# Queries and keys of twelve tiles turned by DMA transposes, with late inputs spread over SyncE's order

## The chip, the cores and the metric

The kernel runs on one core of one Trainium2 chip. The metric is the device time of one execution in microseconds (us), lower is better. The engines are TensorE (PE), VectorE (DVE), ScalarE (ACT), GpSimd (POOL) and SyncE (SP), which here only issues DMAs; each works through its own list of instructions in order and waits on semaphores.

## What is computed

```python
# x: (4, 512, 256) bf16; 16 query heads, 4 key/value heads, head width 16
q, k, v = x @ Wq + bq, x @ Wk + bk, x @ Wv + bv
q = q * cos + rotate_half(q) * sin          # the same for k
attn = einsum('bikgd,bjkd->bkgij', q, k) * 16 ** -0.5     # causal
p = softmax(attn)                            # in float32, then bf16
h = layernorm(x + (p @ v) @ Wo)
# int8 quantization of every token, int8 weight
qh, in_scale = per_token_quant_int8(h)
f = (qh @ weight.T) * in_scale * w_scale + bias          # to float16
out = layernorm(h + f)
```

The 2,048 tokens are 16 tiles of 128 tokens, four tiles for each of the four batches.

## The kernel before

**Tiles and steps.** A step is a letter and a number. For a tile, P projects 128 tokens to queries, keys and values (three matmuls; L756, L759), p copies them from PSUM to `qkv` (ACT, L493), R applies the rotation on GpSimd (L416 to L430; tiles 0 and 1 on VectorE) and leaves `roped`, a ring of two slots, with 1,024 columns: four blocks of 128 for queries, four for keys. T turns the eight blocks on TensorE (`transpose`, eight matmuls, L771) into the PSUM bank `side_ps`, and t copies them to `qkA` (ACT, L497, 128x1024). A slot of `roped` is free again when T of its tile is done.

F steps (176 "fronts", L790 and L791) multiply queries by keys only to find the row maxima, which X steps reduce on VectorE (L606, out of a ring of three banks). K (GpSimd, L440), G (TensorE, L796) and f (ACT, L501) make `peakT` of a tile's maxima, and g (SP, L370) moves it by two DMAs of 4 KB into spare rows of `qkA`. So the maximum is subtracted inside the score product. k (SP, L363) is four DMAs of 16 KB that lay a tile's keys into `kD`, a ring of three slots that first had to be filled with a constant (`own`, 512 KB each): with it the causal mask of the diagonal comes out of the score product too.

S steps (160 scores; L730, on the diagonal L727) wait for g and k of the tile. E takes the exponential (ACT, L487), W multiplies by the values (L748) and sums up in `mix_ps`. n copies the sums of tiles 0 to 12 to `mixs` (ACT, L518), a ring of two; r and N divide (DVE L614, POOL L435).

**Dense part.** Pairs of tiles (`DENSE`) pass U, M (output projection and residual `xres`), statistics, quantization (B, Q, q), D (transpose), L (int8 product), H, Z, Y and O, the store (SP, L378). The last three groups do nearly all of it on VectorE.

**What sets the order.** `ORDER` is a table, written out, with one list of steps per engine. All inputs but the weights and the table are issued by SP ahead of its list (L338 to L352), in this order: the first tokens of `xT`, the bias, more of `xT`, a `kD` slot, the rest of `xT` (768 KB), two more `kD` slots, `wo`, `w8`, `wsc`, `bfc` twice, and `xres` (1 MB, rows of 512 bytes). A step on SP blocks every later one until its semaphore has come and its DMAs are issued.

Of the kernel before, what the change touches and what calls it, by code (L numbers as in the profile page):

```python
# [4 lines left out]
BATCH, SEQ, HID = 4, 512, 256  # L5
# [30 lines left out]
PROB_RING = 8  # L36
DENSE = [(0, 1,), (2, 3,), (4, 5,), (6, 7,), (8, 9,), (10, 11,), (12, 13,), (14,), (15,)]
# [8 lines left out]
FOLD = True  # L46
OWN_RING = 3
# [20 lines left out]
def reduces():  # L68

    out, k = [], 0  # L70
    while k < len(FRONTS):
# [18 lines left out]
        P0 P1 P2 T0 P3 T1 F0 F1 F2 F3 F4 F5 T2 F6 F7 F8 F9 P4 F10 F11 G0 F12 P5 F13 F14 F15 T3 F16 F17 S0 F18 T4 F19 F20 S1 W0  # L90
        F21 F22 G1 F23 S2 P6 F24 F25 S3 W1 F26 T5 W2 W3 F27 F28 F29 S4 S5 F30 P7 F31 S6 F32 F33 S7 G2 F34 W4 S8 F35 S9 W5 T6
        W6 F36 F37 W7 W8 S10 S11 F38 T7 S12 F39 W9 F40 F41 S13 S14 W10 W11 F42 P8 F43 F44 S15 S16 F45 P9 F46 S17 F47 F48 P10
        F49 W12 W13 S18 S19 F50 W14 G3 W15 F51 S20 F52 F53 S21 W16 W17 S22 U0 F54 S23 F55 F56 M0 S24 F57 S25 W18 F58 G4 W19
        S26 W20 F59 S27 W21 W22 W23 S28 F60 F61 S29 F62 T8 W24 S30 F63 F64 F65 W25 W26 S31 G5 F66 W27 W28 S32 W29 F67 F68 S33
        F69 S34 F70 P11 F71 S35 F72 S36 W30 F73 S37 F74 S38 W31 W32 S39 W33 W34 S40 W35 F75 F76 F77 W36 S41 W37 W38 S42 F78 G6
        S43 W39 F79 S44 F80 F81 S45 W40 W41 F82 S46 T9 W42 D0 S47 F83 F84 S48 W43 F85 L0 S49 T10 W44 F86 S50 W45 S51 W46 F87
        W47 W48 U1 F88 S52 F89 W49 S53 F90 F91 W50 W51 S54 F92 S55 T11 F93 F94 F95 S56 M1 G7 S57 W52 W53 F96 W54 S58 F97 S59
        F98 W55 S60 W56 F99 S61 W57 W58 F100 F101 S62 W59 W60 F102 P12 F103 S63 F104 S64 W61 W62 G8 U2 F105 F106 W63 S65 P13
        F107 S66 S67 F108 F109 M2 S68 W64 W65 S69 G9 F110 W66 S70 F111 W67 S71 F112 F113 S72 F114 S73 P14 F115 S74 F116 S75
        F117 P15 W68 F118 S76 W69 W70 S77 D1 F119 S78 W71 F120 F121 W72 S79 S80 F122 T12 W73 S81 W74 W75 L1 F123 S82 T13 W76  # L100
        F124 S83 W77 F125 W78 W79 S84 F126 T14 W80 S85 F127 F128 W81 W82 S86 F129 F130 W83 G10 S87 D2 F131 S88 T15 S89 F132
        W84 F133 W85 S90 F134 S91 F135 W86 F136 L2 S92 G11 F137 S93 W87 W88 S94 F138 W89 S95 U3 S96 W90 W91 F139 S97 F140 M3
        S98 F141 S99 W92 W93 F142 S100 F143 W94 S101 W95 W96 W97 S102 W98 F144 G12 S103 S104 W99 F145 W100 F146 W101 S105 S106
        F147 U4 F148 F149 W102 W103 S107 F150 S108 M4 S109 W104 W105 W106 W107 S110 F151 F152 S111 W108 W109 F153 S112 F154
        W110 S113 F155 S114 F156 F157 F158 S115 G13 W111 D3 S116 F159 W112 W113 S117 F160 S118 L3 S119 F161 W114 S120 W115
# [31 lines left out]
    """,
    "sync": """
        k0 g0 k1 k2 g1 g2 g3 g4 k3 k4 g5 k5 k6 k7 g6 g7 g8 k8 k9 g9 k10 g10 k11 k12 g11 k13 O0 g12 g13 k14 k15 O1 g14 g15 O2
        O3 O4 O5 O6 O7 O8  # L140
# [53 lines left out]
def build(nc, x, xT, wqkv_in, bqkv_in, Wo, wT, w_scale, bias, table, out, own=None):  # L194
# [5 lines left out]
    with ctx:  # L200
# [42 lines left out]
        rden = sb("rden", [128, 2, HEADS], fp32)  # L243
# [19 lines left out]
        mixs = sb("mixs", [128, 2, HEADS * VA], fp32)  # L263
# [18 lines left out]
        def sems(*names):  # L282
            return [sem(name) for name in names]

        table_in, weights_in, bias_in, wo_in, dense_in, xres_in = sems(
            "table_in", "weights_in", "bias_in", "wo_in", "dense_in", "xres_in")
# [10 lines left out]
        x1_ok, x1v_ok, amax_ok, qsc_ok, qrec_ok = sems("x1_ok", "x1v_ok", "amax_ok", "qsc_ok", "qrec_ok")  # L297
        ratio_ok, ratiov_ok, q8_ok = sems("ratio_ok", "ratiov_ok", "q8_ok")
# [31 lines left out]

        slow_tiles = sum(len(DENSE[p]) for p in range(len(DENSE)) if p not in FAST)
# [4 lines left out]
        def _(sp):  # L336
# [4 lines left out]
            for n in range(OWN_RING if FOLD else 0):  # L341
                sp.dma_start(kD[:, n, :, :, :].rearrange("p g t c -> p (g t c)"), own).then_inc(own_in[n], 16)
                if n == 0:
                    sp.dma_start(xt[:, :, SEQ:], xT[:, :, SEQ:]).then_inc(xt_in[2], 16)
            if not FOLD:
                sp.dma_start(xt[:, :, SEQ:], xT[:, :, SEQ:]).then_inc(xt_in[2], 16)
            sp.dma_start(wo[:, :, :], Wo.rearrange("(c p) d -> p c d", p=128)).then_inc(wo_in, 16)
            sp.dma_start(w8[:, :, :], wT.rearrange("(c p) d -> p c d", p=128)).then_inc(dense_in, 16)
            sp.dma_start(wsc[:, :], w_scale.rearrange("d a -> a d").broadcast_to([128, HID])).then_inc(dense_in, 16)
            for m in range(2):  # L350
                sp.dma_start(bfc[:, m, :], bias.rearrange("(a d) -> a d", a=1).broadcast_to([128, HID])).then_inc(dense_in, 16)
            sp.dma_start(xres[:, :, :], x.rearrange("(s p) d -> p s d", p=128)).then_inc(xres_in, 16)  # L352
# [29 lines left out]
        def _(pool):  # L382
# [21 lines left out]
            for kind, u in steps("gpsimd"):  # L404
                if kind == "R":
# [19 lines left out]
                    if u >= 2:  # L425
                        pool.wait_ge(side_full, side_at("T", u - 2) + 1)
# [439 lines left out]
```

## Time and profile before

| | us |
|---|---|
| two timed executions | 160.81 and 162.35, median 161.58 |
| the profiled execution, whole | 163.83 |
| its span, from first to last instruction | 162.0 |
| PE, DVE, ACT, POOL busy in the span | 138.8, 136.5, 124.4, 92.8 |

The profile is of a single execution; its span is 1.8 us shorter than its time, and its time 2.25 us over the median. The chain of waits follows the work back from the last instruction, so it names what an earlier end would have needed. Idle time is told with the releaser, the instruction whose semaphore ended it.

### The profile page before, as it was taken

What the parts mean: (1) busy time and instruction counts of PE and PEld (TensorE: products, weight loads), DVE (VectorE), ACT (ScalarE), POOL (GpSimd) and SP (SyncE); (2) the same over time, 40 slices, a digit from 0 to 9 for tenths busy, and PEclk for the clock granted to TensorE, in tenths of its full rate; (3) what the DMA queues carried; (4) which work ended last, traced back from release to release, by engine and by line L of the source; (5) the groups of instructions that cost most, each with busy time, mean ns of one, the idle gap of its engine ahead of it and who ended that gap; (6) DMA issues with size and microseconds to landing.
All of it is one profiled execution on the core that took longest, in us unless ns stands there. A gap on an engine that the chain in (4) does not pass through costs nothing.

```text
span 162.0 us, 4898 instructions
## 1 busy us (share of the span) xinstructions
PE 138.8 (86%) x1704; PEld 91.1 (56%) x1704; DVE 136.5 (84%) x335; ACT 124.4 (77%) x244; POOL 92.8 (57%) x204
## 2 busy tenths in 40 slices
PE   6799839999999999799999999999999888893310
PEld 6155426584677576667656867667677455471000
DVE  3419836989898899799899999999999799899893
ACT  3245436999899989799999999999999798992000
POOL 1056750842269763074259996994947914094892
PEclk9999996999999999999999999999999999999555
DMA  4999611000000011000010000002001101000035
GB/s 151 318 373 136 194 22 22 2 6 0 6 2 20 18 24 21 18 0 2 6 28 14 16 6 18 18 8 81 4 16 24 67 4 67 0 6 0 0 129 194
DMA packets 11017, 8.28 MB, mean 51 GB/s; under 512 B 6385, under 2 KB 9842, under 8 KB 10994
## 3 DMA queue, kind: packets, MB, share of 16 engines
q1 hardware_dynamic: 10706, 7.54, 16.8%
q10 hardware_dynamic: 288, 0.43, 0.8%
q8 instruction: 14, 0.23, 0.6%
q14 instruction: 9, 0.07, 0.2%
HBM read 4.69 MB, written 2.10 MB: 42 GB/s over the span
## 4 chain that ended last, share of the span: by engine, by line
PE 61%; DVE 13%; SPq 8%; DMA 7%; ACT 4%; issue 4%; POOLq 0%; POOL 0%; ACTq 0%; DVEq 0%
PE front_ps L790 17%; PE score_ps L730 11%; SPq L363 7%; PE score_ps L727 7%; PE mix_ps L748 7%; PE side_ps L771 4%; PE side_ps L756 3%; DVE nmax L606 3%; DMA xt<-in_xT 2%; DMA kD<-qkA 2%; DVE stat L560 2%; PE side_ps L759 2%; DMA qkA<-peakT 2%; PE front_ps L791 2%; PE dense_ps L829 2%
## 5 line engine op out<-in xcount | busy, mean ns | idle before, releaser
L606 DVE TENSOR_REDUCE nmax<-front_ps 128x1 f32<-128x320 f32 (+21 forms) x137 | 88.4, 678 | 13.9 <-PE front_ps L791 12.4
L487 ACT ACTIVATE prob<-score_ps 128x512 bf16<-128x512 f32 x160 | 89.2, 601 | 9.2 <-PE score_ps L727 4.5
L790 PE MATMUL front_ps<-qkA 128*128 128x384 bf16 (+9 forms) x176 | 53.9, 339 | 1.1 <-DVE nmax L606 0.8
L730 PE MATMUL score_ps<-qkA 128*128 128x512 bf16 x96 | 35.3, 380 | 2.5 <-DMA qkA<-peakT 1.6
L791 PE MATMUL front_ps<-tab 128*128 128x32 bf16 (+2 forms) x176 | 32.8, 188 | 0.0
L748 PE MATMUL mix_ps<-qkv,prob 128*128 128x17 bf16 x640 | 32.0, 171 | 0.6 <-ACT prob L487 0.4
L748 PEld LDWEIGHTS mix_ps<-qkv,prob 128*128 128x128 bf16 x640 | 26.8, 96 | 7.1 <-ACT prob L487 1.0
L727 PE MATMUL score_ps<-qkA,kD 128*128 128x128 bf16 x256 | 24.6, 221 | 3.1 <-DMA kD<-qkA 2.6
L790 PEld LDWEIGHTS front_ps<-qkA 128*128 128x128 bf16 x176 | 17.3, 98 | 11.1 <-issue 5.2
L416 POOL TENSOR_TENSOR rot<-qkv,tab 128x320 bf16<-128x320 bf16 x14 | 10.4, 744 | 16.9 <-ACT qkv L493 16.9
L727 PEld LDWEIGHTS score_ps<-qkA,kD 128*128 128x128 bf16 x256 | 15.3, 98 | 7.2 <-DMA qkA<-peakT 2.8
L791 PEld LDWEIGHTS front_ps<-tab 128*128 128x128 bf16 x176 | 17.3, 99 | 3.5
L497 ACT ACTIVATE qkA<-side_ps 128x1024 bf16<-128x1024 bf16 x16 | 16.5, 1034 | 3.6 <-PE side_ps L771 3.4
L435 POOL TENSOR_TENSOR att<-mixs,rden 128x256 bf16<-128x256 f32 x13 | 8.1, 624 | 10.0 <-DVE rden L614 10.0
L730 PEld LDWEIGHTS score_ps<-qkA 128*128 128x128 bf16 x96 | 8.9, 96 | 8.9 <-ACT prob L487 5.9
L398 POOL TENSOR_TENSOR rstd<-vare,mhalf 128x2 f32<-128x2 f32 (+1 forms) x18 | 12.1, 670 | 0.6
L420 POOL TENSOR_TENSOR rot<-qkv,tab 128x160 bf16<-128x160 bf16 x28 | 12.1, 454 | 0.0
L394 POOL TENSOR_TENSOR vare<-mom,epsc 128x2 f32<-128x2 f32 (+1 forms) x18 | 3.5, 197 | 14.2 <-DVE mom L564 14.1
L771 PE MATMUL side_ps<-tab,roped 128*128 128x128 bf16 x128 | 10.6, 230 | 0.0
L493 ACT ACTIVATE qkv<-side_ps 128x384 bf16<-128x384 f32 x13 | 6.4, 492 | 5.1 <-PE side_ps L759 5.1
L440 POOL TENSOR_TENSOR nmax<-nmax 128x16 bf16<-128x16 f32 x16 | 3.5, 218 | 10.5 <-DVE nmax L606 10.5
L430 POOL TENSOR_TENSOR roped<-rot 128x256 bf16<-128x256 bf16 x14 | 9.3, 667 | 0.0
(73 smaller groups left out, 190.1 us busy)
## 6 DMA issues: line engine op xcount, KB each, us to landing
out<-fo SPq DMA_DIRECT2D x7, 256.0 KB, 2.2
kD<-in_own SPq DMA_DIRECT2D x3, 512.0 KB, 7.0
kD<-qkA SPq DMA_DIRECT2D x64, 16.0 KB, 1.9
xt<-in_xT SPq DMA_DIRECT2D x1, 768.0 KB, 6.3
qkA<-peakT SPq DMA_DIRECT2D x32, 4.0 KB
xt<-in_xT SPq DMA_DIRECT2D x2, 128.0 KB, 3.9
bfc<-in_bias SPq DMA_DIRECT2D x2, 128.0 KB, 9.3
out<-fo SPq DMA_DIRECT2D x2, 128.0 KB, 2.0
```

The source lines that it names most:

```text
L363: sp.dma_start(kD[rows, u % OWN_RING, g, :, :], qkA[rows, n, GH + g, TOK * i:TOK * (i + 1)].unsqueeze(1).broadcast_to([DH, SUBS, TOK]))\
L398: pool.tensor_tensor(root[:, part], var_eps[:, part], mhalf[:, two], ALU.pow).then_inc(rooted, len(ms))
L420: pool.tensor_tensor(r2[:, :, :, to], a[:, :, :, of], sinr[:, i:i + 1, to].unsqueeze(1).broadcast_to([128, GROUPS, GH + 1, DH // 2]), ALU. ...
L487: act.activation(prob[:, u % PROB_RING, :].rearrange("p (h t c) -> p t h c", h=GH, c=SUB), score_ps[u % SCORE_RING][:, :].rearrange("p (t ...
L497: act.activation(qkA[:, u // TILES, :, TOK * (u % TILES):TOK * (u % TILES + 1)], side_half.rearrange("p (b c) -> p b c", c=TOK), ACT.Copy) ...
L606: dve.tensor_reduce(to, src, AX.X, ALU.max, negate=True).then_inc(max_ok, 1)
L727: mm = pe.matmul(score_ps[u % SCORE_RING][:, TOK * t:TOK * (t + 1)], kD[:, tile % OWN_RING, g, t, :], qkA[:, n, t, TOK * i:TOK * (i + 1)], ...
L730: mm = pe.matmul(score_ps[u % SCORE_RING][:, :].rearrange("p (t c) -> p t c", c=TOK), qkA[:, n, GH + g, TOK * j:TOK * (j + 1)], qkA[:, n, ...
L748: mm = pe.matmul(mixed[:, GH * g + h, :], pr[:, h, :], qkv[:, tile - tile % TILES + j, g, VAT:VAT + VA], start=(j == 0 and g == 0 and h == ...
L771: mm = pe.transpose(to, roped[:, u % 2, e * TOK:(e + 1) * TOK], ident)
L790: pe.matmul(bank, queries, qkA[:, n, GH + g:GH + g + fit, 0:wide], start=True, stop=False)
L791: mm = pe.matmul(bank[:, :, wide - SUB:wide], sel, tri.unsqueeze(1).broadcast_to([128, fit, SUB]), start=False, stop=True)
```

## The change

Twelve of the sixteen T steps leave TensorE and their t steps leave ScalarE. A new T step on SP issues five DMA transposes for a tile: one for the keys (128 rows by 512 columns of `roped`) and four for the queries (32 rows by 512 columns each), all straight into `qkA`. The fronts and k steps of those tiles, and GpSimd before it writes a slot of `roped` again, now wait until the DMAs have landed (`turned_in`). The loads that SP issued ahead of its list, but for the first five, become C steps in it: C0 and C1 fill the `kD` slots 1 and 2, C2 loads `w8` and `wo`, C3 `wsc` and `bfc`, C4 to C7 `xres` of a batch each. `mixs` and `rden` become rings of four, so n of tile u waits for the division of tile u-4 (before: u-2). All five lists are written anew. (`POOL_AMAX` is false and its code does nothing.)

```diff
+SUMS_RING = 4
+DMA_TURNS = (4, 5, 6, 7, 8, 9, 10, 11, 12, 13, 14, 15, )
+POOL_AMAX = False
...
     "sync": """
-        k0 g0 k1 k2 g1 g2 g3 g4 k3 k4 g5 k5 k6 k7 g6 g7 g8 k8 k9 g9 k10 g10 k11 k12 g11 k13 O0 g12 g13 k14 k15 O1 g14 g15 O2
...
+        C0 C1 k0 k1 g0 k2 g1 C2 C3 T4 g2 T5 k3 T6 g3 C4 k4 T7 g4 T8 g5 k5 T9 g6 k6 T10 C5 g7 k7 T11 k8 T12 g8 g9 k9 T13 g10
+        k10 C6 T14 g11 O0 k11 T15 k12 O1 g12 g13 C7 k13 g14 k14 g15 k15 O2 O3 O4 O5 O6 O7 O8
...
+        def wait_turned(eng, u):
+            if u in DMA_TURNS:
+                eng.wait_ge(turned_in[u % 2], 16 * (SUBS + 1) * sum(v % 2 == u % 2 for v in DMA_TURNS if v <= u))
+            else:
+                eng.wait_ge(side_free, side_at("T", u) + 1)
+
+        def wait_unroped(eng, u):
+            if u in DMA_TURNS:
+                wait_turned(eng, u)
+            else:
+                eng.wait_ge(side_full, side_at("T", u) + 1)
...
+                elif kind == "T":
+                    n, i = u // TILES, u % TILES
+                    sp.wait_ge(roped_set, 6 if FOLD else 4)
+                    wait_roped(sp, u)
+                    sp.dma_start_transpose(out=qkA[:, n, GH:, TOK * i:TOK * (i + 1)], in_=roped[:, u % 2, GH * TOK:BLOCKS * TOK])\
+                        .then_inc(turned_in[u % 2], 16)
+                    for t in range(SUBS):
+                        sp.dma_start_transpose(out=qkA[:, n, t, TOK * i:TOK * (i + 1)].rearrange("p (h c) -> p h c", c=SUB),
+                                               in_=roped[SUB * t:SUB * (t + 1), u % 2, 0:GH * TOK])\
+                            .then_inc(turned_in[u % 2], 16)
...
+                elif kind == "C":
+                    if u < 2:
+                        if FOLD:
+                            sp.dma_start(kD[:, u + 1, :, :, :].rearrange("p g t c -> p (g t c)"), own).then_inc(own_in[u + 1], 16)
+                    elif u == 2:
+                        sp.dma_start(w8[:, :, :], wT.rearrange("(c p) d -> p c d", p=128)).then_inc(w8_in, 16)
+                        sp.dma_start(wo[:, :, :], Wo.rearrange("(c p) d -> p c d", p=128)).then_inc(wo_in, 16)
...
+                    else:
+                        n = u - 4
+                        sp.dma_start(xres[:, TILES * n:TILES * (n + 1), :],
+                                     x[SEQ * n:SEQ * (n + 1), :].rearrange("(s p) d -> p s d", p=128)).then_inc(xres_in[n], 16)
...
-                        pool.wait_ge(side_full, side_at("T", u - 2) + 1)
+                        wait_unroped(pool, u - 2)
...
-                    need(act, att_ok, u - 1)
-                    act.activation(mixs[:, u % 2, :], mix_ps[:, 0:HEADS * VA], ACT.Copy).then_inc(mixed_ok, 1)
+                    need(act, att_ok, u + 1 - SUMS_RING)
+                    act.activation(mixs[:, u % SUMS_RING, :], mix_ps[:, 0:HEADS * VA], ACT.Copy).then_inc(mixed_ok, 1)
...
-                    pe.wait_ge(side_free, side_at("T", tile) + 1)
+                    wait_turned(pe, tile)
```

SP's list of before, from its fifth load to g2 (names: `own`, `wo`, `w`, `wsc`, `bfc`, `xres` are inputs, `kD<-qkA` is a k step, `qkA<-peakT` a g step):

```order
L344 DMA xt<-in_xT 128x2x1536
L342 DMA kD<-in_own 128x2048 x2
L347 DMA wo<-in_Wo 128x2x256
L348 DMA w<-in_wT 128x2x64
L349 DMA wsc<-in_w_scale 128x256
L351 DMA bfc<-in_bias 128x256 x2
L352 DMA xres<-in_x 128x16x256
L363 DMA kD<-qkA 16x4x128 x4
L370 DMA qkA<-peakT 4x4x128 x2
```

The same stretch now, up to T4:

```order
L368 DMA xt<-in_xT 128x2x1536
L402 DMA kD<-in_own 128x2048 x2
L379 DMA kD<-qkA 16x4x128 x8
L396 DMA qkA<-peakT 4x4x128 x2
L379 DMA kD<-qkA 16x4x128 x4
L396 DMA qkA<-peakT 4x4x128 x2
L404 DMA w<-in_wT 128x2x64
L405 DMA wo<-in_Wo 128x2x256
L407 DMA wsc<-in_w_scale 128x256
L409 DMA bfc<-in_bias 128x256 x2
```

Six loads, `xres` among them, stood ahead of k0 and g0; five of them now stand behind g1, and `xres` behind g3, g7, g11 and g13.

SP's list now, from g7 to g9, with k7, T11, k8 and T12 (the transposes stand where no SP step stood before):

```order
L396 DMA qkA<-peakT 4x4x128 x2
L379 DMA kD<-qkA 16x4x128 x4
L386 DMA_TRANSPOSE qkA<-roped 128x4x128
L389 DMA_TRANSPOSE qkA<-roped 128x4x32 x4
L379 DMA kD<-qkA 16x4x128 x4
L386 DMA_TRANSPOSE qkA<-roped 128x4x128
L389 DMA_TRANSPOSE qkA<-roped 128x4x32 x4
L396 DMA qkA<-peakT 4x4x128 x4
```

Between g7 and g8 there was nothing before; now 18 issues stand there, ten of them transposes.

GpSimd's list now, around R13 (`turned_in1` is the landing of T11, `att<-mixs` is N6):

```order
L459 TENSOR_TENSOR rot1<-qkv,tab 128x320 [waits side_free]
L463 TENSOR_TENSOR rot2<-qkv,tab 128x20x8 x2
L471 TENSOR_TENSOR roped<-rot1,rot2 128x4x16 [waits turned_in1,sin_ok,cos_ok]
L473 TENSOR_TENSOR roped<-rot1,rot2 128x4x4x16
L478 TENSOR_TENSOR att<-mixs,rden 128x256 [waits den_ok]
```

Before, the third of these rows waited for TensorE (`side_full`) and stood later in the program, next to R12; now a landing on SP's queue stands ahead of N6.

## Rows read from the trace of the kernel before

**Rows 1.** Busy time by stretch, all engines
```profile
core 0: us, PE busy (x) PEld busy (x) DVE busy (x) ACT busy (x) POOL busy (x), PEclk, DMA share, GB/s
0.00:24.00 24.00, 18.11 (x126) 10.23 (x127) 12.55 (x33) 9.29 (x15) 10.78 (x30) 0.99 0.72 201
24.00:138.00 114.00, 110.13 (x1460) 74.96 (x1459) 104.63 (x237) 106.53 (x214) 68.32 (x144) 0.99 0.08 19
138.00:162.00 24.00, 10.59 (x120) 5.86 (x120) 19.37 (x66) 8.55 (x17) 13.71 (x30) 0.75 0.16 56
```

**Rows 2.** VectorE's wait for fronts, 24 to 138 us (total, times, longest)
```profile
DVE nmax L606 <- PE front_ps L791: 6.0, 13, 1.0
```

**Rows 3.** Chain of waits, 17 to 23 us (start, us, what)
```profile
17.31 0.28 ACT peakT L501
17.59 0.27 SPq L363
...
19.21 3.58 DMA kD<-qkA
22.78 0.14 issue
22.92 0.38 PE score_ps L727 x4
```

**Rows 4.** SP's queue in order of time, 10 to 22 us
```profile
10.87 8.94 SPq L363 DMA_DIRECT2D kD<-qkA  x4
19.84 1.24 SPq L370 DMA_DIRECT2D qkA<-peakT  x2
```

**Rows 5.** Waits in total (waiter <- releaser: us, times, longest)
```profile
PE score_ps L727 <- DMA kD<-qkA: 2.6, 1, 2.6
PE score_ps L730 <- DMA qkA<-peakT: 1.6, 2, 0.8
SPq L370 <- ACT peakT L501: 46.8, 10, 9.5
```

**Rows 6.** DMA queue (packets, MB, share of 16 engines) and k issues (us to landing)
```profile
q1 hardware_dynamic: 10706, 7.54, 16.8%
...
kD<-qkA SPq DMA_DIRECT2D x64, 16.0 KB, 1.9
```

**Rows 7.** Busy time by stretch around the stall
```profile
20.00:23.00 3.00, 0.41 (x6) 0.23 (x5) 0.91 (x2) 0.66 (x1) 2.32 (x5) 1.00 0.15 30
24.00:25.00 1.00, 1.00 (x13) 0.83 (x12) 0.71 (x2) 1.00 (x1) 0.00 (x0) 0.50 0.09 18
28.00:29.00 1.00, 1.00 (x24) 0.93 (x22) 0.86 (x1) 0.76 (x2) 0.76 (x2) 1.00 0.02 4
```

**Rows 8.** Chain of waits, one T step
```profile
28.61 0.46 PE side_ps L771 x8
```

**Rows 9.** The group of t steps
```profile
L497 ACT ACTIVATE qkA<-side_ps 128x1024 bf16<-128x1024 bf16 x16 | 16.5, 1034 | 3.6 <-PE side_ps L771 3.4
```

**Rows 10.** Line of k steps on SP: ns least/median/most
```profile
L363 SPq DMA_DIRECT2D kD<-qkA x64: 585/595/6986, 10.9 to 124.0; - x64
```

**Rows 11.** ScalarE in order of time: f1, f8 and f12
```profile
26.00 0.27 ACT L501 ACTIVATE peakT<-side_ps 32x128 bf16<-32x128 bf16 x1 [0.37 <-PE side_ps L796]
...
78.25 0.25 ACT L501 ACTIVATE peakT<-side_ps 32x128 bf16<-32x128 bf16 x1
...
112.40 0.25 ACT L501 ACTIVATE peakT<-side_ps 32x128 bf16<-32x128 bf16 x1
```

**Rows 12.** TensorE in order of time: S80 and S120, each tile's first score
```profile
88.70 0.51 PE L727 MATMUL score_ps<-qkA,kD 128*128 128x128 bf16 x6
...
118.56 0.38 PE L727 MATMUL score_ps<-qkA,kD 128*128 128x128 bf16 x4
```

**Rows 13.** Chain of waits, in a run of twelve issues and g6 behind it
```profile
60.63 1.22 SPq L363
...
65.77 0.58 SPq L370
66.35 0.04 issue
66.39 1.65 DMA qkA<-peakT
```

More of the change, by code:

```diff
@@ L98 @@
[L98 to L105, printed above, removed]
@@ new lines @@
+        U2 S67 S68 S69 W64 F111 F112 W65 F113 G9 S70 S71 W66 W67 W68 M2 S72 F114 S73 F115 F116 W69 S74 W70 W71 W72 S75 F117
+        W73 S76 F118 S77 F119 W74 D1 F120 S78 F121 S79 W75 F122 W76 S80 W77 S81 W78 W79 G10 S82 F123 S83 F124 F125 W80 S84 W81
+        W82 F126 W83 S85 L1 F127 S86 F128 S87 S88 F129 W84 F130 W85 S89 W86 S90 U3 F131 W87 S91 W88 W89 S92 F132 F133 S93 F134
+        G11 D2 W90 F135 S94 W91 F136 F137 S95 L2 W92 S96 F138 F139 F140 S97 W93 S98 M3 S99 F141 F142 S100 S101 F143 W94 S102
@@ L283, in sems @@
             return [sem(name) for name in names]
-        table_in, weights_in, bias_in, wo_in, dense_in, xres_in = sems(
-            "table_in", "weights_in", "bias_in", "wo_in", "dense_in", "xres_in")
+        table_in, weights_in, bias_in, wo_in, w8_in, dense_in = sems(
+            "table_in", "weights_in", "bias_in", "wo_in", "w8_in", "dense_in")
+        xres_in = sems(*[f"xres_in{n}" for n in range(BATCH)])
         xt_in = [sem(f"xt_in{n}") for n in range(3)]
@@ L297, in build @@
         x1_ok, x1v_ok, amax_ok, qsc_ok, qrec_ok = sems("x1_ok", "x1v_ok", "amax_ok", "qsc_ok", "qrec_ok")
+        turned_in = sems("turned_in0", "turned_in1") if DMA_TURNS else []
+        amaxp_ok, qscp_ok = sems("amaxp_ok", "qscp_ok")
         ratio_ok, ratiov_ok, q8_ok = sems("ratio_ok", "ratiov_ok", "q8_ok")
@@ L340, in _ @@
             sp.dma_start(xt[:, :, 2 * TOK:SEQ], xT[:, :, 2 * TOK:SEQ]).then_inc(xt_in[1], 16)
[L341 to L352, printed above, removed]
+            if FOLD:
+                sp.dma_start(kD[:, 0, :, :, :].rearrange("p g t c -> p (g t c)"), own).then_inc(own_in[0], 16)
+            sp.dma_start(xt[:, :, SEQ:], xT[:, :, SEQ:]).then_inc(xt_in[2], 16)
             for kind, u in steps("sync"):
@@ L371, in _ @@
                                      peakT[a::2, u, :]).then_inc(peak_in[i], 16)
+                elif kind == "C":
+                    if u < 2:
+                        if FOLD:
+                            sp.dma_start(kD[:, u + 1, :, :, :].rearrange("p g t c -> p (g t c)"), own).then_inc(own_in[u + 1], 16)
+                    elif u == 2:
+                        sp.dma_start(w8[:, :, :], wT.rearrange("(c p) d -> p c d", p=128)).then_inc(w8_in, 16)
+                        sp.dma_start(wo[:, :, :], Wo.rearrange("(c p) d -> p c d", p=128)).then_inc(wo_in, 16)
+                    elif u == 3:
+                        sp.dma_start(wsc[:, :], w_scale.rearrange("d a -> a d").broadcast_to([128, HID])).then_inc(dense_in, 16)
+                        for m in range(2):
+                            sp.dma_start(bfc[:, m, :], bias.rearrange("(a d) -> a d", a=1).broadcast_to([128, HID]))\
+                                .then_inc(dense_in, 16)
+                    else:
+                        n = u - 4
+                        sp.dma_start(xres[:, TILES * n:TILES * (n + 1), :],
+                                     x[SEQ * n:SEQ * (n + 1), :].rearrange("(s p) d -> p s d", p=128)).then_inc(xres_in[n], 16)
                 elif kind == "O":
@@ L446, in _ @@
                     moments(u, mom, vare, nmean, rstd, shift, mom_ok, pre_ok, rstd_ok, shift_ok)
+                elif kind == "A":
+                    ms, part, done = tiles_of(u)
+                    pool.wait_ge(dense_free, dense_at("M", u) + 1)
+                    pool.wait_ge(x1_ok, u + 1)
+                    pool.tensor_reduce(amax[:, part], x1[:, part, :], AX.X, ALU.max,
+                                       apply_absolute_value=True).then_inc(amaxp_ok, len(ms))
+                    pool.wait_ge(amaxp_ok, done)
+                    pool.tensor_scalar(qsc[:, part], amax[:, part], Q_EPS, 1.0 / 127.0, ALU.max, ALU.mult).then_inc(qscp_ok, len(ms))
                 elif kind == "Q":
@@ L636, in _ @@
                     ms, part, done = tiles_of(u)
-                    dve.wait_ge(dense_free, dense_at("M", u) + 1)
-                    if len(ms) == 2 and u not in FAST:
-                        dve.wait_ge(x1_ok, u + 1)
-                    if len(ms) == 2 and u in FAST:
-                        dve.wait_ge(x1v_ok, u + 1 - FAST[0])
-                    dve.tensor_reduce(amax[:, part], x1[:, part, :], AX.X, ALU.max,
-                                      apply_absolute_value=True).then_inc(amax_ok, len(ms))
-                    dve.wait_ge(amax_ok, done)
-                    dve.tensor_scalar(qsc[:, part], amax[:, part], Q_EPS, 1.0 / 127.0, ALU.max, ALU.mult).then_inc(qsc_ok, len(ms))
-                    dve.wait_ge(qsc_ok, done)
+                    if POOL_AMAX and u not in FAST:
+                        dve.wait_ge(qscp_ok, done)
+                    else:
+                        before = slow_tiles if POOL_AMAX else 0
+                        dve.wait_ge(dense_free, dense_at("M", u) + 1)
+                        if len(ms) == 2 and u not in FAST:
+                            dve.wait_ge(x1_ok, u + 1)
+                        if len(ms) == 2 and u in FAST:
+                            dve.wait_ge(x1v_ok, u + 1 - FAST[0])
+                        dve.tensor_reduce(amax[:, part], x1[:, part, :], AX.X, ALU.max,
+                                          apply_absolute_value=True).then_inc(amax_ok, len(ms))
+                        dve.wait_ge(amax_ok, done - before)
+                        dve.tensor_scalar(qsc[:, part], amax[:, part], Q_EPS, 1.0 / 127.0, ALU.max, ALU.mult)\
+                            .then_inc(qsc_ok, len(ms))
+                        dve.wait_ge(qsc_ok, done - before)
                     if LINEAR_ACT and u not in FAST:
@@ L670, in _ @@
                     ms, part, done = tiles_of(u)
[L671 to L672 removed]
+                    if u == (FAST[0] if LINEAR_ACT else 0):
+                        dve.wait_ge(dense_in, 16 * 3)
                     dve.wait_ge(dense_full, dense_at("L", u) + 1)
```

104 lines of the change are left out of this document (54 added, 50 removed).

## Prediction

> **What bounds the kernel now.** I read the busy time by stretch first. Between 24 and 138 us all three large engines are nearly full: PE 110.1 of 114 us, ACT 106.5, DVE 104.6 [rows 1]. PE has 3.9 us left, so it is the bound there, but DVE is only 5.5 us behind; 6.0 us of its idle time is waiting for fronts [rows 2]. Ahead of 24 us PE is busy 18.1 us and DVE 12.6. After 138 us PE (10.6 of 24) and ACT (8.6) are loose; DVE (19.4) carries the dense chain of the last groups [rows 1].
>
> Then the chain of waits, for the stall that lies ahead of 24 us. PeakT of tile 0 is copied at 17.3 to 17.6 us, but SP is still issuing k0: its four DMAs occupy the queue from 10.87 to 19.81 us, g0 follows, and k0's last piece lands 3.58 us after its issue; only then does the first score start, at 22.92 [rows 3, 4]. PE waits 2.6 us for it in one piece [rows 5]. The four issues took 8.94 us where one normally takes 0.595, and the longest took 6.99 [rows 4, 10]: SP was stopped behind the loads. In normal times a piece lands after 1.9 us [rows 6]. Behind the stall PE runs at a granted clock of 0.50 (1.2 GHz) at 24 to 25 us, after 3 us in which it was busy 0.41; at 28 to 29 us it has 2.4 GHz again [rows 7].
>
> Last SP's own line. It is not counted as busy, but it is the engine that gets the work: it waits 46.8 us in all for peakT [rows 5], so it has time to give; and where issues queue up in a row (k5 to k7, twelve of them), g6 comes only behind them, at 65.77, and lands 1.65 us after its issue [rows 13].
>
> **The start.** Six issues, 1.6 MB (`wo`, `w8`, `wsc`, `bfc` twice, `xres`), leave the place ahead of k0. What still stands there is `xT` and the `kD` constants. With SP no longer stopped, k0 and k1 (8 issues x 0.635 us, the median 0.595 and 0.04 between two) are out some 5 us after 10.87, ahead of peakT of tile 0 at 17.59. g0 then goes at once: 17.59 + 1.24 (two issues, rows 4) - 0.04 + 1.65 [rows 13] + 0.14 [rows 3] = 20.6 us against 22.92, or 2.3 us; PE's list also has S0 two fronts nearer to G0, so nothing of its own holds it longer. I take 2.8 us, between 2.3 and 3.6 (what the whole way of the last piece, 3.58, would give). If the constants that are left stop SP as long as before, it is 0 (rival C). With a short stall the clock should not fall. The price of the fall: PE works about 4 us at half clock, of which at most half, 2 us, is lost; DVE and ACT have gaps there too. I take 1.3 us in the profiled execution (0 to 2).
>
> **TensorE and ScalarE.** Twelve T steps x 0.46 us [rows 8] = 5.5 us leave PE, twelve t steps x 1.03 [rows 9] = 12.4 us leave ACT, all in the full stretch (T4 to T15). PE comes to 104.6 of what may be 108.5 us, ACT to 94. DVE keeps its 104.6 and so becomes as full as PE, 96% of 108.5. Ends: 0 if DVE can't be packed tighter than now, 5.5 if it can. I take two thirds, 3.6 us, because nearly all of its idle time there is waiting for fronts, and these now come sooner. After 138 us nothing is taken away: 0. The 1.6 us of PE's waits for g [rows 5] stay in the sum as they are.
>
> **SyncE, the unknown.** No transposing DMA is in the trace. Five issues a tile; plain ones cost 0.595 + 0.04 (rows 10 and the gap in rows 13), so a T step costs x = 5 x 0.635 = 3.2 us. Ends: 3.0 (g's two in 1.24) and 6.3 (the slow one in a run, 1.22 [rows 13], five times); the stopped issue of 6.99 us [rows 10] would be an end far beyond, 35 us a tile. I take 3.2, the nearest row. What can SP bear? From f1's end (26.27, rows 11) g8 must be issued so that S80 is not late. S80 is the second score of the six matmuls at 88.70, so at about 88.9 [rows 12]; less 1.24 for g8, 1.65 landing and 0.14 start, 85.9. That leaves 59.6 us. In it stand seven g (8.7 us), six k of 2.54 (15.2), seven loads (4.4) and nine T: 28.3 + 9x, so x may be 3.48. The same to g12 and S120 at 118.56: 89.3 us, 45.4 + 12x, x up to 3.66. At 3.2 it fits with 2.5 us to spare at g8, although f8 is over at 78.50 [rows 11]: SP reaches g8 at about 83.3, some 5 us behind f8, which the 10 us between f8 and S80 cover. Cost 0. The slack of 46.8 us is then used up; from x = 3.66 each further 0.1 us costs 12 x 0.1 = 1.2 us.
>
> Two more waits. The fronts of a tile wait for a landing; T steps are issued 15 fronts and more ahead of it, some 10 us against 3.2 + 2, so cost 0. GpSimd waits for the landing of T(u-2) in R(u): behind R13 stands N6, then U3 and the dense part of tiles 6 and 7. GpSimd is busy 68 of 114 us [rows 1] and the ring of four lets n go on two tiles further: 0 as long as SP is in time, part of the rival below if not.
>
> **DMA queue.** 10,706 packets took 16.8% of 16 x 162 us, 41 ns each [rows 6]. A tile is 256 KB: in runs of 256 bytes 1,024 packets, x 41 ns / 16 = 2.6 us; with the query half in the 64-byte runs of its destination (32 columns), 2,048 + 512 packets, 6.6 us. Twelve tiles add 31 or 79 us to the 9 that the queue is busy in the stretch (0.08 of 114, rows 1). At 31 it is no bound; at 79 a g behind a T lands up to 5 us later, which is like x = 4.2. I take the lower.
>
> On this the Trainium skill speaks twice. Advanced Engine Details and Errata, X-Bar Transpose (TRN2), says transposing DMAs are as fast as regular ones; that is x = 3.2. DMA: Bandwidth & Descriptors, under the section on why a semaphore goes up by 16, gives for generations before the newest 631 sequencer cycles a small transposing instruction against 512 a plain one, and for SBUF to SBUF 262,144 cycles for 8,192 tiles, one push a tile. By the ratio alone an issue would be 0.73 us, x = 3.9, an estimate, and 2 to 3 us late at g12; with the pushes added (64 tiles of 16 by 128, 2,048 cycles, some 2.4 us by the same scale) x = 6.2 and 30 us late. No row here shows either.
>
> **The sum.** 163.83 - 2.8 - 1.3 - 3.6 + 0 = 156.1 us by the profiled execution. Its time stands 2.25 us over the median 161.58 of the two runs; from the median the same terms give 153.9. I take 155.0.
>
> **Rivals.**
> A, slower: a transposing issue holds SP clearly longer than a plain one. At 1.0 us (x = 5.2) SP is late at g12 by 12 x (5.2 - 3.66) = 18 us: 155 + 18 = 173. The whole gain of 7.7 is gone at x = 4.3, 2% slower from 4.6. For it: no row shows the instruction, and even plain issues reached 1.22 us in a run; SP must issue for 84 of 89 us (45.4 + 12 x 3.2), in list order. Against: the median over 64 issues is 0.595 with a least of 0.585 [rows 10], so issuing depends little on load once the start is over. The same rival takes in the queue at 79 us.
> B, the middle: DVE gives no room, or x is near 4. The start's gain alone: 161.58 - 2.8 = 158.8; with x = 4 and all else as forecast, 155 + 4 = 159. For it: DVE is full at 92% already, and its load doesn't change. Against: its 6.0 us of waits for fronts.
> C: the start stalls as before, as 1 MB of constants is still ahead of k0: 155 + 2.8 + 1.3, 159 at most. Against: 1.6 MB less stands in the queue.
>
> **How the numbers follow.** Forecast 0.58, A 0.26, B and C together 0.16. A change of 2% (3.2 us, to 158.3 or 164.8) is about what a measurement of this kernel can tell. The forecast is faster by over 2% throughout. B and C lie at 158.8 to 159, just within; 0.02 of them I give to faster. A reaches from 159 (x = 4) to 187 (x = 6.3), and 0.03 of it lies within. So faster 0.58 + 0.02 = 0.60, same 0.16 - 0.02 + 0.03 = 0.17, slower 0.26 - 0.03 = 0.23. The range: below, the full 5.5 of PE and 3.6 of the start, from the median, 161.58 - 5.5 - 3.6 - 1.3 = 151.2, rounded to 150.5; above, A up to x = 5.1 (155 + 17), 172, beyond which I leave 0.1. The forecast's own range is 151 to 158.
>
> **What would show it.** The start: the first score at about 20.2 us, no issue of k0 over 1 us, no clock of 0.50 behind. PE and ACT: 12 T and t steps fewer, PE at about 133 us busy, the stretch up to the tail shorter by some 6 us, DVE over 95% busy in it. SP: the T issues at about 0.6 us, g8 issued within 6 us of f8, no wait of S80, S92 or S120 for a landing of over 1 us. Wrong would be: issues of a T over 0.75 us, scores or fronts waiting for peakT's or the transposes' landing by several us each, SP's waits for peakT near zero; or DVE's idle time as large as before.

## The result and the profile after

The changed kernel takes 201.0 us (median of 11 runs, 199.6 to 205.0) against 163.3 us (10 runs of the kernel before): a ratio of 1.236, 95% interval 1.228 to 1.244, 24% slower. The profiled execution has a span of 198.2 us.

Busy time by stretch, cut where the full stretch begins and ends (columns as in [rows 1]):

```profile
0.00:24.00 24.00, 19.52 (x163) 11.10 (x164) 15.77 (x39) 13.18 (x23) 10.77 (x30) 1.00 0.46 149
24.00:175.00 151.00, 114.33 (x1352) 72.74 (x1352) 104.31 (x234) 97.45 (x197) 68.52 (x147) 0.89 0.22 41
175.00:198.20 23.20, 9.06 (x100) 4.84 (x96) 18.44 (x64) 6.91 (x14) 13.15 (x28) 0.74 0.20 69
```

VectorE has the same work in the middle stretch as before (104.3 and 104.6 us), but the stretch is 151 us long in place of 114 [rows 1]: all 37 us that were lost lie there. ScalarE did lose 9 us of work. TensorE's busy time did not fall (114.3 us, 110.1 before): 96 matmuls of T went, but its granted clock is 0.89 of 2.4 GHz in the mean, and at the lower clock the others take longer. The last section has two rows on how the clock falls behind a stop.

SP's queue in order of time, from g7 to g9, is the row that explains it:

```profile
91.53 1.20 SPq L396 DMA_DIRECT2D qkA<-peakT  x2
92.85 2.61 SPq L379 DMA_DIRECT2D kD<-qkA  x4
95.56 1.25 SPq L386 DMA_TRANSPOSE qkA<-roped  x1
96.85 6.24 SPq L389 DMA_TRANSPOSE qkA<-roped  x4
103.20 2.51 SPq L379 DMA_DIRECT2D kD<-qkA  x4
105.81 1.21 SPq L386 DMA_TRANSPOSE qkA<-roped  x1
107.07 5.08 SPq L389 DMA_TRANSPOSE qkA<-roped  x4
112.19 2.35 SPq L396 DMA_DIRECT2D qkA<-peakT  x4
```

and ScalarE's row for f8, with TensorE's for S80:

```profile
96.62 0.27 ACT L554 ACTIVATE peakT<-side_ps 32x128 bf16<-32x128 bf16 x1 [0.22 <-PE side_ps L851]
```
```profile
114.57 0.59 PE L785 MATMUL score_ps<-qkA,kD 128*128 128x128 bf16 x4 [5.39 <-issue]
```

The peaks of tile 8 are ready at 96.9 us. SP is in the middle of T11, then has k8 and T12 to issue, and comes to g8 at 112.2. TensorE is idle for 5.4 us ahead of S80. A T step takes 6.4 us, not 3.2: the lines of the transposing issues and, for comparison, of the k steps (ns, least/median/most; DMA to landing in us) are

```profile
L386 SPq DMA_TRANSPOSE qkA<-roped x12: 1188/1230/2262, 23.4 to 140.6; - x12
DMA to landing us min/median/max: 2.4/2.6/6.2
```
```profile
L389 SPq DMA_TRANSPOSE qkA<-roped x48: 1206/1239/2426, 24.8 to 146.4; - x48
DMA to landing us min/median/max: 2.3/2.4/5.1
```
```profile
L379 SPq DMA_DIRECT2D kD<-qkA x64: 586/599/1140, 9.2 to 172.2; - x64
```

The chain of waits, by engine and by line, then some of the waits in total, the last of them SP's own:

```profile
SPq 59%; DVE 14%; PE 12%; issue 5%; DMA 4%; ACT 3%; POOL 1%; POOLq 0%; DVEq 0%
SPq L389 30%; SPq L379 14%; SPq L386 7%; SPq L396 6%; DVE nmax L659 4%; PE front_ps L845 2%; DVE fo L733 2%; DMA xt<-in_xT 2%; DMA qkA<-peakT 2%; DVE stat L613 2%; PE side_ps L814 2%; SPq L413 1%; PE score_ps L788 1%; PE mix_ps L806 1%; DVE q L719 1%
```
```profile
DVE nmax L659 <- PE front_ps L846: 42.0, 38, 6.0
...
PE score_ps L788 <- DMA qkA<-peakT: 19.6, 7, 5.1
...
POOL roped L471 <- DMA qkA<-roped: 17.6, 5, 8.2
...
SPq L396 <- ACT peakT L554: 8.5, 2, 7.8
```

SP is 59% of the chain. Its wait for peakT, 46.8 us before [rows 5], is 8.5 us in two pieces, and the longer one, 7.8 us, lies behind the last T step: no spare time is left, and the others wait for SP.

The start did what it should, and more: the first score begins at 17.57 us against 22.92 [rows 3].

```profile
17.57 0.40 PE L785 MATMUL score_ps<-qkA,kD 128*128 128x128 bf16 x4 [0.24 <-DMA qkA<-peakT]
```

### The profile page after: what moved, and what is told of

The parts are those of the page before. It is cut to its first block, busy times and chain, and to the rows that moved or that the text cites. A ratio compares the mean times of both kernels' runs of the same rounds, so it can differ in the third digit from the quotient of the medians.

```text
span 198.2 us, 4758 instructions
## 1 busy us (share of the span) xinstructions
PE 142.9 (72%) x1608; PEld 88.7 (45%) x1608; DVE 138.5 (70%) x335; ACT 117.5 (59%) x232; POOL 92.4 (47%) x204
## 4 chain that ended last, share of the span: by engine, by line
SPq 59%; DVE 14%; PE 12%; issue 5%; DMA 4%; ACT 3%; POOL 1%; POOLq 0%; DVEq 0%
SPq L389 30%; SPq L379 14%; SPq L386 7%; SPq L396 6%; DVE nmax L659 4%; PE front_ps L845 2%; DVE fo L733 2%; DMA xt<-in_xT 2%; DMA qkA<-peakT 2%; DVE stat L613 2%; PE side_ps L814 2%; SPq L413 1%; PE score_ps L788 1%; PE mix_ps L806 1%; DVE q L719 1%
## 5 line engine op out<-in xcount | busy, mean ns | idle before, releaser
L540 ACT ACTIVATE prob<-score_ps 128x512 bf16<-128x512 f32 x160 | 90.0, 595 | 46.7 <-PE score_ps L788 32.7
L845 PE MATMUL front_ps<-qkA 128*128 128x384 bf16 (+9 forms) x176 | 57.5, 359 | 6.8 <-DMA qkA<-roped 4.8
L788 PE MATMUL score_ps<-qkA 128*128 128x512 bf16 x96 | 39.9, 432 | 20.9 <-DMA qkA<-peakT 19.6
L846 PE MATMUL front_ps<-tab 128*128 128x32 bf16 (+2 forms) x176 | 34.1, 195 | 0.0
L806 PE MATMUL mix_ps<-qkv,prob 128*128 128x17 bf16 x640 | 33.1, 172 | 0.8 <-ACT prob L540 0.7
L806 PEld LDWEIGHTS mix_ps<-qkv,prob 128*128 128x128 bf16 x640 | 28.4, 99 | 10.0 <-issue 2.8
L785 PE MATMUL score_ps<-qkA,kD 128*128 128x128 bf16 x256 | 25.3, 225 | 9.6 <-issue 5.4
L788 PEld LDWEIGHTS score_ps<-qkA 128*128 128x128 bf16 x96 | 9.7, 105 | 29.6 <-issue 21.8
L471 POOL TENSOR_TENSOR roped<-rot 128x64 bf16<-128x64 bf16 x14 | 4.3, 304 | 18.8 <-DMA qkA<-roped 17.6
L503 POOL TENSOR_SCALAR ratio<-x,qrec 128x256 bf16<-128x256 bf16 x12 | 5.6, 476 | 8.2 <-DVE qrec L707 8.2
```

The source lines that it names most:

```text
L540: act.activation(prob[:, u % PROB_RING, :].rearrange("p (h t c) -> p t h c", h=GH, c=SUB), score_ps[u % SCORE_RING][:, :].rearrange("p (t ...
L785: mm = pe.matmul(score_ps[u % SCORE_RING][:, TOK * t:TOK * (t + 1)], kD[:, tile % OWN_RING, g, t, :], qkA[:, n, t, TOK * i:TOK * (i + 1)], ...
L788: mm = pe.matmul(score_ps[u % SCORE_RING][:, :].rearrange("p (t c) -> p t c", c=TOK), qkA[:, n, GH + g, TOK * j:TOK * (j + 1)], qkA[:, n, ...
L806: mm = pe.matmul(mixed[:, GH * g + h, :], pr[:, h, :], qkv[:, tile - tile % TILES + j, g, VAT:VAT + VA], start=(j == 0 and g == 0 and h == ...
L845: pe.matmul(bank, queries, qkA[:, n, GH + g:GH + g + fit, 0:wide], start=True, stop=False)
L846: mm = pe.matmul(bank[:, :, wide - SUB:wide], sel, tri.unsqueeze(1).broadcast_to([128, fit, SUB]), start=False, stop=True)
```

## The experiments

Theory H: a transposing issue holds SP for 1.24 us, whatever it moves, and SP, which works its list in order, is the bound. Rivals: P, an issue is paid by how much it turns; Q, the 15,800 additional packets delay every landing; O, the new lists are bad in themselves; G, what costs is GpSimd's waits for landings, with a ring of two slots.

**plain60.** Sixty plain DMAs in the places of the sixty transposing ones; queries and keys of batches 1 to 3 are copies of batch 0's.

```diff
+sp.wait_ge(peak_in[i], 32)
-sp.dma_start_transpose(out=qkA[:, n, GH:, ...], in_=roped[:, u % 2, GH * TOK:BLOCKS * TOK])
+sp.dma_start(qkA[:, n, GH:, ...], qkA[:, 0, GH:, ...])      # and four of 128x128 for the queries
```

> The changed kernel with its 60 transposing DMAs replaced by 60 plain ones of the same sizes in the same places: queries and keys of batches 1 to 3 become copies of those of batch 0, so the output is not the reference's. Theory H (each transposing issue holds SP 1.24 + 0.04 us whatever it moves, and SP in list order is the bound): a T step costs 5 x 0.635 = 3.2 us instead of 6.4, SP has some 84 of 89 us to issue between g1 and g12, and the time falls to 155 to 161 us. Rival Q (the DMA queue: 15,800 more packets delay every landing): the packets stay, so the time stays near 200. Rival O (the new lists are bad in themselves): near 200 as well.

162.8 us (160.5 to 163.8), ratio to before 0.987 (0.976 to 0.997). The added wait, for the peaks of batch 0 whose columns are copied, costs nothing that the trace shows. The packets of the changed kernel and of plain60, from their pages:

```profile
DMA packets 26809, 11.43 MB, mean 58 GB/s; under 512 B 20641, under 2 KB 26146, under 8 KB 26786
```
```profile
DMA packets 25849, 11.42 MB, mean 71 GB/s; under 512 B 19681, under 2 KB 25186, under 8 KB 25826
```

So neither the bytes and packets (Q) nor the lists (O) cost the 37 us; the kind of the sixty issues does. But 162.8 lies 1.8 us above the 155 to 161 that I expected, and SP has next to no time left even here: it waits for peakT three times, and 7.8 of the 9.5 us lie behind the last T step.

```profile
SPq L396 <- ACT peakT L554: 9.5, 3, 7.8
```

**one12.** One transposing DMA a tile, 128 by 1,024, in place of five; queries of tiles 4 to 15 in an order that the reference doesn't have.

```diff
+sp.dma_start_transpose(out=qkA[:, n, :, ...], in_=roped[:, u % 2, 0:BLOCKS * TOK])
```

> The changed kernel with one transposing DMA a tile in place of five, 128 rows by 1,024 columns, the same bytes. The queries of tiles 4 to 15 land in another order of columns than the reference needs, so the output is not the reference's; the work is. Theory H: 12 issues of 1.28 us, x = 1.3, SP has 45.4 + 15.4 = 61 of 89 us to issue, time 152 to 158 us, and the issue lasts 1.24 us although it moves 2 to 8 times as much as before. If an issue is paid by what it turns (rival P): about 5 us for one, and the time stays near 190. Rival Q (queue): near 200. Rival O (lists): near 200.

160.5 us (157.8 to 163.1 in four runs; no interval). Its issues:

```profile
L386 SPq DMA_TRANSPOSE qkA<-roped x12: 1231/1270/1800, 26.2 to 102.4; - x12
DMA to landing us min/median/max: 3.0/3.1/6.2
```

1.27 us for 128x1024, 1.23 for 128x512, 1.24 for 32x512: the size grows 8-fold from the smallest to the largest, the hold by 2.5%. So P falls, and the hold is as H has it; the time lies 2.5 us above the 152 to 158 expected. SP again waited 26.0 us for peakT. The landings are later than in the changed kernel (3.1 us against 2.4 and 2.6) and the kernel is 40 us faster, so the time of landing is not the cause either.

**three12.** Three a tile, the same bytes; queries again in another order.

```diff
+for t in range(2):
+    sp.dma_start_transpose(out=qkA[:, n, 0:GH, TOK * i + 64 * t:...], in_=roped[64 * t:64 * (t + 1), u % 2, 0:GH * TOK])
```

> The changed kernel with three transposing DMAs a tile (keys once, queries in two halves of 64 rows), the same bytes; the queries of tiles 4 to 15 land in another order than the reference needs, so the output is not the reference's. Dose of theory H, between one issue (160.5 us) and five (201): x = 3 x 1.28 = 3.8 us against the 3.66 that I worked out as what SP can bear, so 12 x 0.2 = 2 us late: 161 to 166 us. If the cost simply grew with the number of issues (10 us for each, no slack on SP): 181.

169.6 us (168.5 to 170.1), ratio 1.032 (1.025 to 1.040). More issues a tile cost more, but only from a threshold on: one issue a tile 160.5, three 169.6, five 201.0. From three to five, 12 x 2.56 = 30.7 us more to issue made the kernel 31.4 us longer, one for one. From one to three, the same 30.7 us cost 9.1: the rest was SP's spare time. With x for SP's time on one tile's T step, as in the prediction, what SP can bear is x = 3.84 - 9.1 / 12 = 3.1 us a tile, not the 3.66 that I worked out (2.9 if one12's fastest run, 157.8, is taken); the 161 to 166 that I expected was too low for that reason.

**ring4.** Four slots of `roped`, and GpSimd waits for the landing of tile u-4.

```diff
-    wait_unroped(pool, u - 2)
+    wait_unroped(pool, u - 4)      # and roped[:, u % 4, ...] throughout
```

> The changed kernel with four slots of roped instead of two, so that GpSimd waits for the landing of the tile four back and not two back. Theory G (GpSimd's 17.6 us of waits for landings, with everything behind them in its list, are what costs): 183 to 187 us. Theory H: these waits are a shadow of SP, 198 to 203 us, the landings of T steps not earlier by over 1 us.

201.1 us (199.5 to 203.9), ratio 1.228 (1.216 to 1.239). G falls for the changed kernel: with SP full, GpSimd's 17.6 us of waits for landings cost nothing of their own.

**late, late_ring4, late_f0.** The kernel before with single parts of the change: the inputs as C steps; in addition the ring of sums of four; or, in addition to late, F0 ahead of T1 in TensorE's list.

```diff
-k0 g0 k1 k2 g1 g2 g3 g4 ...
+C0 C1 k0 g0 k1 k2 g1 C2 C3 g2 g3 C4 g4 ...
```
```diff
-P3 T1 F0 F1
+P3 F0 T1 F1
```

> The kernel before, with its lists and its T steps on TensorE, but the late inputs as C steps in SP's list (two kD slots ahead of k0, the rest behind g1, g3, g6, g10 and g13); the ring of copied sums stays at two. It measures the term of the start alone. My sum had 2.8 us: first score at about 20.2 us instead of 22.92, ratio 0.975 to 0.99, no granted clock of 0.50 behind it. If it gains nothing, the start that the changed kernel shows (first score at 17.57) comes from its lists alone.

> The kernel late (inputs as C steps, T on TensorE, the lists of before) with the ring of copied sums of four in place of two, nothing else. My step: the ring alone gives nothing, since no wait of ScalarE for a division is in the trace of before: ratio to before as late's, 0.985 to 0.993. If n did wait for N in the shadow of something: faster by over 1 us than late.

> The kernel late with one swap in TensorE's list, F0 ahead of T1 as in the changed kernel. In the traces the first front's reduce starts at 12.5 us in before and 10.15 in the changed one. Theory S: the start's gain of 5.4 us in the changed kernel is 3.0 from the loads and 2.4 from this swap; then late_f0 has its first score at about 17.6 us, 2.4 sooner than late, and is 1 to 2.4 us faster than late as a whole. If VectorE's full stretch behind takes it back: the first score at 17.6 but the same time as late.

late: 161.6 us, ratio 0.989 (0.982 to 0.996). SP is no longer stopped: the four issues of k0 take 2.67 us where they took 8.94 [rows 4], and the first score starts at 19.95 us.

```profile
10.78 2.67 SPq L389 DMA_DIRECT2D kD<-qkA  x4
17.36 1.24 SPq L406 DMA_DIRECT2D qkA<-peakT  x2
```
```profile
19.95 0.38 PE L795 MATMUL score_ps<-qkA,kD 128*128 128x128 bf16 x4
```

late_ring4: 161.7 us, 0.985 (0.978 to 0.992), not to be told from late: the ring alone gives nothing. late_f0: 162.2 us, 0.981 (0.972 to 0.989), first score at 17.33: the changed kernel's start is 3.0 us from the loads and 2.6 from the swap. As a whole the swap's gain (0.8% against late by the ratios) is inside the intervals, and the medians, 162.2 and 161.6, show none.

**keys12, keys_ring4, keys_pos.** A version with twelve transposing issues and nothing left out: late_ring4 with the keys by one DMA transpose a tile, queries by TensorE (four matmuls, a copy of 128x512). Then with four slots of `roped`; then with the T steps at other places of SP's list, and with it F0 ahead of T1 and the C steps placed as in late_f0_c below.

```diff
 keys12    ... g1 C2 C3 T4 g2 T5 T6 g3 C4 T7 g4 k3 k4 T8 T9 g5 k5 k6 T10 k7 g6 ...
 keys_pos  ... g1 T4 C2 g2 T5 C4 g3 T6 T7 C3 g4 k3 k4 g5 k5 k6 k7 C5 g6 T8 T9 g7 T10 ...
```

> The kernel late_ring4 with the keys alone of tiles 4 to 15 turned by one DMA transpose a tile on SP (twelve issues), the queries still by TensorE (four matmuls, copy of 128x512). Theory H: SP bears it (45 + 12 x 1.28 = 61 of 89 us), TensorE loses 12 x 0.23 = 2.8 us, ScalarE 12 x 0.5 = 6 us. If VectorE bounds the stretch, 0 to 1 us less than late_ring4, 159.5 to 162 us; if TensorE did, 2.8 us less, about 158.5.

> keys12 with four slots of roped instead of two, nothing else. keys12 took 184.8 us where theory H gave 160, though SP had time (it waited 56 us for peakT), so H alone is not the whole: its twelve issues of 1.2 us are few. Theory G2: R(u) on GpSimd waits for the landing of T(u-2), K and N stand behind it in GpSimd's list, and the T steps stood behind g steps on SP, so the two lists wait for each other in turn (22.1 us of such waits in four pieces). With four slots the waits go: 159 to 163 us. If not G2 but the T steps on SP themselves delay what stands behind them: 178 to 186 us.

> keys_ring4 with the same twelve key transposes at other places of SP's list: each behind a g step that it used to stand ahead of (two at a time at most), the C steps as in late_f0_c and F0 ahead of T1 as there. Theory L (in a list worked in order it is the place of an issue ahead of a g that is due, and of a big load ahead of a small landing, that costs, not the issue's 1.28 us): 159 to 163 us. If the twelve issues cost wherever they stand: 170 to 176, as keys_ring4. Against late_f0_c (160.4) it tells what 2.8 us less on TensorE and 3 us less on ScalarE are worth when VectorE is as full as it is: if 157 to 158.5, they are worth their whole length.

All three missed what I had expected (about 160): 184.8 us, ratio 1.115 (1.106 to 1.123); 175.0, 1.063 (1.054 to 1.071); 171.6, 1.049 (1.037 to 1.061). Yet SP had time in each: it waited 56.0, 46.7 and 42.5 us for peakT. In keys12 GpSimd waited for landings:

```profile
POOL roped L475 <- DMA qkA<-roped: 22.1, 4, 7.4
```

In keys_ring4 that wait is gone, and 10 us with it, but scores wait for peaks, which land late behind T steps and loads:

```profile
PE score_ps L798 <- DMA qkA<-peakT: 10.7, 4, 4.6
```

In keys_pos the T steps stand behind the g steps; the scores' wait falls to 2.6 us, and now the fronts wait:

```profile
PE front_ps L855 <- DMA qkA<-roped: 8.0, 3, 3.3
```

keys_pos and late_f0_c (160.4 us, below) have the same lists but for the T steps on SP (keys_pos has besides them the four slots of `roped`, and less to turn on TensorE), so twelve issues, some 15 us in all, cost 11 us here although SP had 42.5 us to wait. My rival for keys_pos, that they cost wherever they stand (170 to 176), has the number; the new places gave 3.4 us at most, with intervals that overlap. These lists are those of before, in which a tile is projected and rotated shortly ahead of its first front; a T step then has hardly a place that is both early enough for the fronts and not in front of a g. In the changed kernel's lists (one12) the projections come far sooner, and twelve issues find room. That this earlier projecting is the reason was not tried by itself; it is argued from the two sets of lists.

**late_f0_c and one12_c.** The C steps placed by the traces: in late_f0, with a ring of four, the residual of batch 0 directly behind g2, `wsc` and `bfc` behind g3, those of batches 1 and 2 ahead of g6 and g10; in one12, T4 ahead of C2, and C3 behind g3.

```diff
-g1 C2 C3 g2 g3 C4 g4      g1 C2 C3 T4 g2 T5 k3 T6 g3 C4
+g1 C2 g2 C4 g3 C3 g4      g1 T4 C2 g2 T5 k3 T6 C4 g3 C3
```

> late_f0 with the ring of sums of four and the C steps placed by what the traces show: the residual of batch 0 directly behind g2 (the first output projection waited 1.6 us for it), wsc and bfc behind g3, the residuals of batches 1 and 2 ahead of g6 and g10. Expected 1 to 2 us less than late_f0: ratio to before 0.965 to 0.98. If VectorE's full stretch takes it: the same as late_f0, 0.98.

> one12 (one transposing issue a tile, queries in an order that the reference does not have, so the output is not the reference's) with T4 ahead of the loads C2 and the load C3 moved behind g3. In one12 the peaks of tile 2 took 4.77 us to land behind five loads (1.65 else), which is what is left of theory Q, and VectorE was busy 29.7 of 36 us in that stretch. If that contention costs: 2 to 3 us less than one12 (160.5), 156 to 158.5. If TensorE's freed time is worth nothing for other reasons: no change.

late_f0_c: 160.4 us, ratio 0.972 (0.965 to 0.979), the fastest version that leaves nothing of the computation out or changed; it is faster than the kernel before and the changed one. one12_c: 158.3 us, 0.964 (0.957 to 0.971). The profile of one12 has VectorE busy 29.7 of the 36 us from 24 to 60; in one12_c it is 32.9, and behind that it is full:

```profile
24.00:60.00 36.00, 35.36 (x427) 21.98 (x428) 32.94 (x60) 30.05 (x64) 18.59 (x42) 1.00 0.43 76
60.00:100.00 40.00, 38.45 (x516) 26.58 (x515) 39.25 (x91) 36.61 (x75) 28.68 (x61) 1.00 0.36 67
```

## Why the prediction was wrong

**SyncE, the failed step.** "I take 3.2, the nearest row." A transposing issue was priced as a plain one, 0.595 us; it holds SP for 1.24 us. x is 5 x (1.24 + 0.04) = 6.4 us, just past the upper end that I had from the slow issue [rows 13], 6.3. plain60 shows that this, and nothing else of the change, costs the 37 us: the same list with plain issues takes 162.8 us.

**What SP can bear.** 3.66 us was too generous; the runs with one, three and five issues give 3.1. The account 45.4 + 12x counts too little time to issue. From g1 to g12 SP's queue shows, in plain60, in three12 and in the changed kernel,

```profile
21.52 1.20 SPq L396 DMA_DIRECT2D qkA<-peakT  x2
...
114.73 2.33 SPq L396 DMA_DIRECT2D qkA<-peakT  x4
```
```profile
21.11 1.20 SPq L396 DMA_DIRECT2D qkA<-peakT  x2
...
121.02 2.33 SPq L396 DMA_DIRECT2D qkA<-peakT  x4
```
```profile
19.68 1.20 SPq L396 DMA_DIRECT2D qkA<-peakT  x2
...
151.00 2.34 SPq L396 DMA_DIRECT2D qkA<-peakT  x4
```

that is 93.2, 99.9 and 131.3 us, where 45.4 + 12x gives 83.8, 91.5 and 122.2. Of the 8 to 9 us that are missing each time, SP waited at most 1.1. The rest is in the steps, as plain60's queue has them: k steps of 2.6 to 3.3 us with 0.1 between steps, where 2.54 was counted, and T steps of 3.3 to 4.4 us, where 3.2 was, since single issues take longer. Nine us over twelve tiles are 0.75, and 3.66 - 0.75 = 2.9. So even with x = 3.2, as I took it, no slack was left, and plain60 sits on the threshold. Had a transposing issue cost no more than a plain one, the forecast would still have missed: 162.8, not 155.

**Rival A** was the right one, with 0.26. That a transposing issue holds SP longer and makes it late held; its price, 1.0 us an issue, was too low, and the queue, which it took in as well, had no part (plain60). With x = 6.4 the prediction's own formula gives 155 + 12 x (6.4 - 3.66) = 188. The limit of 3.1 in place of 3.66 adds 7, and the 160.5 of one12 in place of 155 adds 5.5: 200, and 201.0 was measured. (3.1 was read from one12 and three12; what this sum tests is that each further microsecond counts whole.) Of the 5.5, some 1.8 are the base: the median of before was 161.58 in two runs and 163.3 in ten. Its threshold for "slower by 2%" (x = 4.6) lies high: three12, with x = 3.84, is 3.2% over. The range ended at 172 because I had cut A off at x = 5.1, though the rows went to 6.3.

**The Trainium skill's rules.** Of the two that the prediction weighed, the Trainium skill's Advanced Engine Details and Errata, X-Bar Transpose (TRN2), says that transposing DMAs are "as fast as regular DMAs". That roughly fits the landing (32 KB: 2.4 us against 1.9 of plain60's plain ones; 128 KB: 2.6 against 2.4), not the issue. The Trainium skill's DMA: Bandwidth & Descriptors, in the section on why a semaphore goes up by 16, gives 631 cycles (for a transpose from HBM to SBUF) against 512, a factor of 1.23. That has the right sign, but the lines show 1.24 against 0.60 us, a factor of 2.07. The estimate with a part for each tile pushed, x = 6.2, came close to the 6.4 by luck: by it the single issue of 128x1024, 64 tiles, would hold SP for some 3.1 us, and it held it for 1.27.

**The start.** 2.8 us was about right for the loads (3.0 in late's trace; 1.1% of the whole time, 1.8 us, arrives at the end). I missed F0 ahead of T1, a difference of one word in TensorE's list, worth 2.6 us at the first score. The granted clock from 18 to 28 us stays at 1.00 in the changed kernel and in late, as forecast; whether the 1.3 us for it were right no run tells apart.

**TensorE and ScalarE.** 3.6 us was too much. Between one12_c (T off both engines) and late_f0_c (T on them) lie 0.8%, 1.3 us, with intervals that overlap; their lists differ too. VectorE is the likely reason, as the lower end of that step (0) had it: busy for 39.3 of the 40 us from 60 to 100 us in one12_c, it leaves nothing there. No run with less work on VectorE tests this.

**The ring, GpSimd's wait, the packets.** Right at 0 for the changed kernel: late_ring4, ring4 and plain60. The queue's share of 0.22 over 151 us is 33 us, near the lower of the two figures forecast for it (31 + 9). GpSimd's wait, 17.6 us and not 0, was no cost there because SP hid it; between keys12 and keys_ring4, which is without it, lie 10 us. The queue did cost something that my sum did not have: a small landing behind big loads. In one12's chain of waits the peaks of tile 2 take

```profile
30.22 4.77 DMA qkA<-peakT
```

in place of 1.65 us [rows 13]; with the loads out of their way one12_c has a median some 2 us lower, though the times of the two overlap (one12 157.8 to 163.1, one12_c 156.9 to 159.3).

## What to carry to other kernels

Price an instruction that no trace shows by how long its issue holds the engine that issues it, and add that to this engine's list: a queue that looks free by its busy time may be full by its issues, and then each additional microsecond counts whole. When the sum says "just fits", the range must reach to the far end of the unknown price, for behind the threshold it is multiplied by the number of tiles. And a queue with time to spare is no proof that it bears more issues: twelve of them, some 15 us, made keys_pos 11 us longer than late_f0_c. That their place in the list does it (ahead of a small transfer that is due, behind the work that feeds them) fits the waits, but moving them gained little, so it is not shown.

## What the hardware showed that I had not expected

A DMA transpose issued by SP holds its queue for 1.23 to 1.27 us, twice a plain issue (0.60), and the same for 32x512, 128x512 and 128x1024 elements of two bytes; it lands after 2.4 to 3.1 us. One large transpose costs SP what one small one does. TensorE also works more slowly behind a stop. In the changed kernel it did next to nothing from 109.00 to 114.57 us, and in the stretch from S80 on its granted clock is 0.50, 1.2 GHz; it took 0.59 us for four score matmuls where it had taken 0.38 to 0.40 us ahead of the stop:

```profile
109.00:114.57 5.57, 0.18 (x6) 0.11 (x5) 2.02 (x4) 0.47 (x1) 3.58 (x8) 0.97 0.09 19
114.57:116.00 1.43, 1.43 (x21) 1.33 (x21) 0.00 (x0) 0.81 (x2) 0.88 (x2) 0.50 0.03 8
```

The changed kernel from 24 to 60 us, to be held against one12_c's row of the same stretch above, with a granted clock of 0.81 against 1.00:

```profile
24.00:60.00 36.00, 28.01 (x272) 15.36 (x271) 22.22 (x41) 19.50 (x40) 9.61 (x22) 0.81 0.25 50
```
